# Four reorderings in a twelve-stage decoder kernel: division, end of norms, scores, context load

## The diff under test

Four edits. In `narrow_heads` the division of a sequence moves to the end of VectorE's slot that weighs it. `normalize` no longer runs eight `keep_clock` matmuls behind its last transposes. In `l1_cross_attention` TensorE's slot puts scores and weighing next to each other ahead of the projections, only the first projection stands between them and the second half of the turning, and VectorE copies the weighted values one slot earlier, behind the maxima. The context and the four small vectors are sent in the first norm, behind the first attention's weights.

```diff
@@ normalize, TensorE
                     for i in range(NQ - 3, NQ):
                         evacuated[i % 2].wait(pe, i // 2, 1)
                         logits.rows(i)
-                keep_clock(nc, c, spare, 8)
@@ narrow_heads, VectorE
                 def slot(t, i, g):
                     if has(t, 2):
                         maxima(t + 2, i % 2, 0)
-                    if has(t, -1):
-                        divide(t - 1, 1 - i % 2)
-                    if has(t, 2):
                         maxima(t + 2, i % 2, 1)
                         top_copy(t + 2, i % 2)
                     if has(t, -1):
                         add(t - 1)
                     if i % 2 == 1 and has(t, 1):
                         v_copy(g + 1, 1 - i // 2, t)
+                    divide(t, i % 2)
...
                 def after():
-                    divide(B - 1, 1)
                     add(B - 1)
@@ l1_cross_attention, TensorE
                     if live(two):
                         turn(two[0], two[2], 0)
+                    if has(t, 0):
+                        scores(t, s, u)
+                    if live(three):
+                        weigh(*three)
                     for i in mine[:1]:
                         project(t + 1, 1 - s, i)
-                    if has(t, 0):
-                        scores(t, s, u)
                     if live(two):
                         turn(two[0], two[2], 1)
-                    for i in mine[1:2]:
-                        project(t + 1, 1 - s, i)
-                    if live(three):
-                        weigh(*three)
-                    for i in mine[2:]:
+                    for i in mine[1:]:
                         project(t + 1, 1 - s, i)
@@ l1_cross_attention, VectorE
-                    one, two, four = (earlier(t, s, u, lag) for lag in (1, 2, 4))
-                    if live(four):
-                        o_copy(*four)
+                    one, two, three = (earlier(t, s, u, lag) for lag in (1, 2, 3))
                     if live(two):
                         copy_turned(two[0], two[2], 0)
                     if live(one):
                         invert(one[0], one[2])
+                    if has(t, 0):
+                        maxima(t, u)
+                    if live(three):
+                        o_copy(*three)
                     for i in mine[:1]:
                         v_copy(t + 1, 1 - s, i)
-                    if has(t, 0):
-                        maxima(t, u)
@@ program
         def inputs(sp):
 
             sp.dma_start(c["x"][:, :, :], T["x"].rearrange("b s d -> s b d")).then_inc(x_in, 16)
+
+        def l0_norm(loads):
+            def dma(sp):
+                loads["dma"](sp)
+                context(sp)
+            normalize(nc, c, "n0a", c["x"], 128, c["nT"], ["ln"], loads=dict(loads, dma=dma))
+
+        def context(sp):
+
             sp.dma_start(c["ctx"][:, :, :], T["ctx_1024"].rearrange("b s d -> s b d")).then_inc(context_in, 16)
             for i, n in enumerate(names):
...
-            lambda: l0_attention(nc, c, T, normed("n0a")),
+            lambda: l0_attention(nc, c, T, l0_norm),
```

## The computation

```python
x = x + _L0_attn_ref(_layernorm(x), ...)              # 16 heads of 8 columns, 128 keys
...
x = x + _L1_xattn_ref(ctx_1024, _layernorm(x), ...)   # 16 heads of 64 columns, keys: 77 context + 128 own tokens
...
x = x + _L3_xattn_ref(ctx_1024, ctx_1024, _layernorm(x), ...)   # 16 heads of 8 columns, 77 keys

# every attention, for each head:
weight = softmax(q @ k.T * scale)
out = (weight @ v) @ Wo
```

## Where the time went without the edit

| what | value |
|---|---|
| time, median of 3 (lowest to highest) | 3007.36 us (3004.16 to 3008.44) |
| the profiled execution: time, span | 3010.11 us, 3008.3 us |
| mean granted TensorE clock | 0.918 |
| TensorE busy | 2572.3 us (86%) |
| VectorE busy | 1720.4 us (57%) |
| ScalarE busy | 1275.1 us (42%) |
| copy of turned probabilities, layer 1 cross-attention (L1726) | 256 of 685 ns |
| its row maxima (L1711) | 128 of 1009 ns |
| row maxima of layer 0's attention (L1024) | 64 of 1225 ns |

### One profiled run, no edit

The page is one execution under the profiler, slowest core; times in us unless marked ns, Lnnn a source line. Parts: engine busy times, 40 slices in busy tenths (PEclk is TensorE's granted clock), DMA queues, the critical chain, the costliest instruction groups (busy, mean ns, idle before and its releaser), DMA issues. The chain is left out here.

```text
span 3008.3 us, 73991 instructions
## 1 busy us (share of the span) xinstructions
PE 2572.3 (86%) x25429; PEld 2086.9 (69%) x25429; DVE 1720.4 (57%) x4320; ACT 1275.1 (42%) x3972; POOL 1010.9 (34%) x1278
## 2 busy tenths in 40 slices
PE   5998896488999999999655799989986997996796
PEld 3776784276777777777655777777875876776685
DVE  2555586855666666666565556655344984554334
ACT  2443344454444444443324355542542653432353
POOL 2000443333232323222234334435542542011744
PEclk8999997599999999999788999989996998997898
DMA  2000000002000000000200000012420000001332
GB/s 51 2 0 1 13 0 8 4 29 81 0 0 0 0 0 0 0 0 0 59 1 5 22 1 1 1 48 83 117 70 20 1 1 4 1 0 43 119 102 83
DMA packets 108176, 73.21 MB, mean 24 GB/s; under 512 B 19087, under 2 KB 101232, under 8 KB 107731
## 3 DMA queue, kind: packets, MB, share of 16 engines
q1 hardware_dynamic: 99795, 53.96, 6.5%
q0 software_dynamic: 8192, 16.79, 1.8%
HBM read 42.15 MB, written 28.57 MB: 24 GB/s over the span
## 5 line engine op out<-in xcount | busy, mean ns | idle before, releaser
L1511 POOL TENSOR_TENSOR l_xattn_probs<-l_xattn_probs,l_xattn_rsum 128x820 f32<-128x820 f32 x128 | 198.7, 1552 | 509.5 <-DVE l_xattn_rsum L1718 509.5
L1673 ACT ACTIVATE l_xattn_probs<-l_xattn_scores,l_xattn_neg_max 128x205 f32<-128x205 f32 x512 | 214.2, 430 | 169.6 <-DVE l_xattn_neg_max L1711 169.6
L1726 DVE COPY l_xattn_probs_t<-l_xattn_pt 103x512 f32<-103x512 f32 x256 | 175.4, 685 | 64.5 <-PE l_xattn_pt L1597 64.5
L2703 DVE TENSOR_TENSOR l_ffn_hidden<-l_ffn_silu,l_ffn_up 128x256 f32<-128x256 f32 x184 | 77.5, 421 | 185.8 <-ACT l_ffn_silu L2531 176.1
L1597 PE MATMUL l_xattn_pt<-ident,l_xattn_probs 128*103 128x128 f32 x1024 | 167.1, 286 | 4.5 <-DVE l_xattn_probs_t L1726 2.9
L1597 PEld LDWEIGHTS l_xattn_pt<-ident,l_xattn_probs 128*103 128x103 f32 x1024 | 127.2, 169 | 43.6 <-issue 43.4
L2531 ACT ACTIVATE l_ffn_silu<-l_ffn_gate 128x256 f32<-128x256 f32 x184 | 70.5, 383 | 196.9 <-PE l_ffn_up L2442 196.8
L2343 POOL DMA_INDIRECT mix_in<-l_ffn_tokens,l_ffn_row_of x128 | 123.2, 963 | 86.0 <-DVE l_ffn_row_of L2610 48.8
L1711 DVE TENSOR_REDUCE l_xattn_neg_max<-l_xattn_scores 128x4 f32<-128x820 f32 x128 | 129.2, 1009 | 38.7 <-PE l_xattn_scores L1583 38.4
L1614 PEld LDWEIGHTS l_xattn_o<-l_xattn_probs_t,l_xattn_v 103*64 103x64 f32 x2048 | 109.2, 136 | 60.3 <-issue 55.8
L1614 PE MATMUL l_xattn_o<-l_xattn_probs_t,l_xattn_v 103*64 103x128 f32 x2048 | 140.1, 279 | 0.7 <-DVE l_xattn_heads_out_t L1734 0.7
(11 more groups left out here) (738 smaller groups left out, 7212.6 us busy)
## 6 DMA issues: line engine op xcount, KB each, us to landing
mix_out<-l_ffn_sorted SPq DMA_DIRECT2D x20, 512.0 KB, 3.2
l_ffn_sorted<-mix_in SPq DMA_DIRECT2D x12, 512.0 KB, 5.7
mix_in<-zeros SPq DMA_DIRECT2D x10, 512.0 KB, 4.8
l_ffn_sorted<-mix_in SPq DMA_DIRECT2D x8, 448.0 KB, 6.4
mix_in<-l_ffn_tokens,l_ffn_row_of POOLq DMA_INDIRECT x128, 2.2
l_ffn_sorted<-mix_in SPq DMA_DIRECT2D x8, 256.0 KB, 2.9
mix_out<-l_ffn_sorted SPq DMA_DIRECT2D x8, 192.0 KB, 2.1
out<-x_tokens SPq DMA_DIRECT2D x2, 640.0 KB, 4.3
```

The lines of the kernel that those rows point to most:

```text
L1511: nc.gpsimd.tensor_tensor(P[:, u, :, 0:NK], P[:, u, :, 0:NK], rsum[:, u, :].unsqueeze(2).to_broadcast([128, 4, NK]), ALU.mult) \
L1673: last = nc.scalar.activation(P[:, u, hh, 0:NK], S_ps[:, u % 2, eo, jj * NK:(jj + 1) * NK], ACT.Exp, bias=nmax[:, u % 2, eo, jj:jj + 1], a ...
L1726: nc.vector.tensor_copy(PT[:, u % 2, pair, :], PT_ps[0:KH, :]).then_inc(turned_copied.sem, 1)
```

## Expected

TensorE was taken to bound both attentions, the last engine at the barrier the start and norms. Savings of 4.5 + 9 + 6 + 8, some 27 us, gave 2980 us, range 2950 to 3012.

## Measured

Run time went down by 1.4%.

The changed kernel takes 2964.91 us, median of 4 runs (2963.02 to 2967.48), against 3007.9 us of the kernel before beside it (3004.16 to 3009.61). The ratio is 0.9859, 95% interval 0.9845 to 0.9874: 1.4% or 42 us faster. 2980 us was forecast, with 2950 to 3012 as the range.

The account below looks back on a forecast made before the run.

Parts of the forecast that it names:

- The norms: Norm ends: without spare matmuls each ends 1.06 us earlier, some 15 us over about fifteen norms; 9 us kept.
- The clock's discount: Stages behind norms: TensorE pauses a microsecond longer, first matmuls run slower where the granted clock falls; 15 us became 9.
- The start: Kernel start: with the context sent later, the first norm begins near 13.5 us instead of 18.09, saving 4.5 us.
- The 8-column attentions: Eight-column attentions: weighing loses its 0.26 us wait for the division, 17 us over 64 slots; 6 us kept after later maxima.
- The new wait for the first maxima: Eight-column attentions: in every second slot the moved division delays the next maxima and second scores by about half a microsecond.
- Layer 1's cross-attention: Layer 1 cross-attention, new order: 26 us won by fewer shape changes, 16 us lost to copy waits; 8 us kept.
- Scores beside weighing: Layer 1 cross-attention: saves one change of matmul shape per slot, 0.2 us each, 26 us over 128 slots.
- The turning behind the third slot: Layer 1 cross-attention: too little work covers its 0.69 us copy; about 0.5 us lost in each of 32 sequences, 16 us.
- The feared second wait: Layer 1 cross-attention: turning waits 0.6 us in two slots of four, 38 us lost against 20 won, 3026 us; slower 0.16.

## Review

### Why the forecast had the right side and was 15 us short

The direction and the range hold. The forecast was 27 us; 42 us were measured, and 12 of the 15 us between them belong to the norms. Term by term:

- **The norms: the main cause, and the term that was mis-sized.** The forecast took the 1.06 us by which the spare matmuls outlast VectorE's last copy in the first norm, times about fifteen norms, 15 us, and kept 9 after a discount for a lower clock. Taking the spare matmuls away, with nothing else changed, saved 21.4 us (17.5 to 25.6), half of the whole gain. The step that failed was to read one norm for all. Three of the fifteen also make router logits, and there the spare matmuls come behind everything else and run at 1.2 GHz (granted clock 0.50): 3.76 us in place of 1.95, all of it in front of the barrier. Without them the next stage started 0.75 us behind the logits instead of 4.34. The norm of the context in layer 2 is a fourth: its spare matmuls took 3.71 us, also at 0.50, and it hands over 2.96 us earlier without them. By the handovers of all fifteen the 15 us should have been 25.3. With the spare matmuls removed from the three router norms alone the kernel took 10.5 us less, and from the other twelve alone 9.0 us less. That the twelve give just the 9 us that were forecast for all fifteen is chance. The diff held the warning: right above the removed line stands the branch for logits, and no row of such a norm was read.
- **The clock's discount** was about right, as far as the runs can tell. The forecast held back 6 us. Of the 25.3 us that the handovers gain, 21.4 were measured, so 4 us (0 to 8) were given back; in the twelve norms without logits it was 5.5 us (2 to 9). Only part of that was found in the traces: layer 3's cross-attention had 0.74 of full speed instead of 0.80 in its first 60 us whenever the spare matmuls ahead of it were gone, and that stage gave back 1.5 to 3 us. In layer 0's attention such a cost could not be told from the 2 us by which that stage differs between kernels that leave it alone. That the clock took the rest too is not shown. "TensorE: Matmul & The Clock Gate" of the Trainium skill, section "What's actually happening", has the lower clock as the default that activity lifts. In layer 3's stage the traces go the same way, with 0.74 where the spare matmuls were gone and 0.80 where they stood.
- **The start**: 4.5 us forecast, 5.1 us measured with the later context alone. The norm starts at 12.9 us instead of 18.1. `x` lands 9.8 us after its issue instead of 10.6, and nothing behind it is delayed. Right.
- **The 8-column attentions**: 6 us forecast, 9.0 us (6.0 to 11.7) measured with the division moved alone. The argument was that weighing no longer waits for the division, and that in every second slot the scores behind the first maxima come half a microsecond later. Both effects are there. TensorE's wait for the division fell from 25.4 to 4.4 us. The new wait for the first maxima was rarer and shorter than forecast: 0.2 and 0.5 to 0.6 us by turns in every second slot of layer 0, 0.3 to 0.5 us in every fourth of layer 3, 7.2 us in all, where the forecast held back 11. The waits alone would give 13.8 us, but in that kernel's trace the two stages are only 5.6 us shorter. What took the rest is open, so it is partly luck that they came near the 6 us forecast. Another 3.4 of the 9 us lie in a stage that the edit does not touch, where the granted clock rose earlier. Why it did was not tried; that part is open.
- **Layer 1's cross-attention**: 8 us forecast as 26 won and 16 lost, with 2 us of discount; 6.3 us (3.6 to 9.0) less was measured with the new order alone. Scores beside weighing save one change of matmul shape, and 6.3 us net with 10.9 us of new waits put that at about 0.13 us a slot (17 us over 128 slots), not 0.2. The turning behind the third slot waits 0.3 to 0.4 us for its copy, not 0.5. Gain and loss both came out a third smaller, and the errors cancelled. The feared second wait, in two slots of four, did not come: 35 waits in 32 sequences.

The four parts, each timed alone, add to 41.8 us, and the whole change saved 42. So in the total the gains do not rest on one another, as far as four intervals of 3 to 4 us to either side can show. Within a stage it need not be so: layer 3's cross-attention became 6.2 us shorter with the whole change, 3.7 us shorter with the division alone, and 0.5 to 1.8 us longer without the spare matmuls. Why the three do not add up was not tried.

### What to carry to other kernels

When one edit sits in a helper, read its effect at each kind of call: the same eight matmuls cost 1.05 us where copies hid them and the clock was high, and 3.0 to 3.6 us where they came last and the clock was low. Here, spare work that keeps the clock up cost more in front of a barrier (25.3 us) than it gave back behind it (about 4 us). On an engine without idle time a new order still won a little (6.3 us) by fewer changes of matmul shape, and paid for it with waits at a single-buffered bank (10.9 us).

### What was not expected of the hardware

- Sixteen spare records took 1.95 us behind the first norm's transposes (granted clock 1.00) and 3.76 us behind router matmuls of 8 columns (granted clock 0.50), though TensorE was busy for 8.79 of 9 us there. Behind the transposes of layer 2's context they took 3.71 us, again at 0.50. A busy engine by the profile was not one at full clock.
- Layer 2's cross-attention, with unchanged instructions, took 3.4 us less when only the division in other stages was moved, its first 40 us at a mean granted clock of 0.90 instead of 0.78. The same page of the Trainium skill ("TensorE: Matmul & The Clock Gate", "What's actually happening") calls the number of matmuls at the lower clock variable between runs of one kernel. The two clock readings, from two kernels with the same instructions in that stage, are in line with that; no two traces of one kernel show it. A difference of a few microseconds in a stage that was not edited should not be put down to the edit without a further run.
